# Reciprocals and coefficients of two heads in one operation each, and a ring of six units, in a differential attention layer

**Profiler page.** The page is one execution under the profiler, slowest core; times in us unless marked ns, Lnnn a source line. Parts: engine busy times, 40 slices in busy tenths (PEclk is TensorE's granted clock), DMA queues, the critical chain, the costliest instruction groups (busy, mean ns, idle before and its releaser), DMA issues. The chain is left out here.

```text
span 1068.4 us, 21439 instructions
## 1 busy us (share of the span) xinstructions
PE 926.4 (87%) x6695; PEld 729.5 (68%) x6695; DVE 740.1 (69%) x2630; ACT 650.3 (61%) x1879; POOL 479.2 (45%) x716
## 2 busy tenths in 40 slices
PE   4598998999998738999899999735999999999997
PEld 4477777777775526788666667634776767769987
DVE  3699999999998645565422223654878777786775
ACT  2598988998998514322233332114777777787874
POOL 2277787777767543047400003722521111017994
PEclk9599999999999859999999999867999999999999
DMA  9889979988987049102122222349434633405550
GB/s 214 210 192 172 208 172 190 183 201 182 173 200 159 1 154 348 45 26 104 60 74 90 89 70 79 99 107 210 70 59 57 146 60 55 60 2 168 178 178 30
DMA packets 106094, 135.53 MB, mean 127 GB/s; under 512 B 10176, under 2 KB 79744, under 8 KB 105856
## 3 DMA queue, kind: packets, MB, share of 16 engines
q1 hardware_dynamic: 96208, 119.35, 48.7%
q0 software_dynamic: 3072, 8.39, 2.4%
q10 hardware_dynamic: 6704, 6.43, 1.7%
HBM read 79.87 MB, written 16.52 MB: 90 GB/s over the span
## 5 line engine op out<-in xcount | busy, mean ns | idle before, releaser
L410 ACT ACTIVATE d_Z<-d_Z,d_negmax 128x256 f32<-128x256 f32 x512 | 253.4, 498 | 31.1 <-DVE d_negmax L497 30.2
L497 DVE CUSTOM_DVE_ANT_0 d_Z<-d_scores,d_bias 128x256 f32<-128x256 f32 x512 | 191.0, 410 | 0.0
L237 POOL TENSOR_SCALAR d_second<-d_Z,d_coef,minus_lambda 128x256 f32<-128x256 f32 x256 | 141.2, 561 | 35.0 <-PE d_turned L324 23.9
L322 PE MATMUL d_turned<-ident,d_Z 128*128 128x128 f32 x512 | 129.1, 291 | 1.6 <-POOL d_second L237 1.6
L1686 ACT ACTIVATE p_Z<-p_Z,p_negmax 128x256 f32<-128x256 f32 x256 | 114.7, 500 | 14.9 <-DVE p_negmax L1829 13.9
L324 PE MATMUL d_turned<-ident,d_second 128*128 128x128 f32 x512 | 122.3, 278 | 0.0
L1829 DVE CUSTOM_DVE_ANT_0 p_Z<-p_scores,p_bias 128x256 f32<-128x256 f32 x256 | 97.0, 417 | 21.5 <-PE p_scores L1510 21.5
L764 PE MATMUL r_up<-r_xT,r_Wup 128*128 128x512 f32 x384 | 93.7, 401 | 5.8 <-POOL r_Wdown L681 5.2
L714 POOL DMA_INDIRECT r_each_up<-r_answers,r_spot_i x32 | 33.0, 1031 | 143.6 <-issue 143.3
L410 ACT ACTIVATION_READ_ACCUMULATOR d_Z<-d_Z,d_negmax 128x1 f32 x512 | 96.7, 189 | 0.0
L312 PE MATMUL d_scores<-d_k_st,d_q_st 48*128 48x256 f32 x512 | 65.9, 337 | 33.2 <-DVE d_negmax L497 27.0
(11 more groups left out here) (262 smaller groups left out, 2065.0 us busy)
## 6 DMA issues: line engine op xcount, KB each, us to landing
d_bias<-in_mask_full SPq DMA_DIRECT2D x64, 512.0 KB, 6.7
d_k_st<-d_k_src SPq DMA_DIRECT2D x96, 128.0 KB, 5.7
d_q_st<-d_q_src SPq DMA_DIRECT2D x96, 128.0 KB, 6.6
p_wide<-p_source SPq DMA_DIRECT2D x96, 128.0 KB, 4.6
p_own_raw<-in_L_ffn_w SPq DMA_DIRECT2D x10, 1024.0 KB, 8.3
p_PT<-in_L_ffn_w SPq DMA_DIRECT2D x6, 1024.0 KB, 6.5
r_slots<-r_zeros SPq DMA_DIRECT2D x1, 4992.0 KB, 18.6
r_rows<-r_slots SPq DMA_DIRECT2D x39, 128.0 KB, 2.0
```

Of the source, the lines that this page charges most:

```text
L237: last = nc.gpsimd.tensor_scalar(second[:, v % 2, q, :], Z[:, v % 4, 1, q, :], coef[:, v % 4, q:q + 1], mem["minus_lambda"][:, v % H:v % H ...
L322: nc.tensor.matmul(out, Z[:, u % 4, 0, q, k * P:(k + 1) * P], ident[:], is_transpose=True, start=True, stop=False)
L410: last = nc.scalar.activation(Z[:, u % 4, m, q, :], Z[:, u % 4, m, q, :], ACT.Exp, bias=negmax[:, u % 4, m, q:q + 1], scale=-1.0, accum_ou ...
L497: nc.vector.tensor_tensor_reduce(Z[:, u % 4, m, q, :], psS[u % 2][m][:, q * S:(q + 1) * S], bias[:, u % MASKS, q, :], -1.0, FLT_MAX, ALU.a ...
```

**Timings so far.**

| | before |
|---|---|
| median of 3 runs | 1069.69 us (1069.43 to 1073.84) |
| the profiled execution's time | 1070.14 us |
| its span | 1068.4 us |
| granted TensorE clock, mean share of full | 0.948 |
| busy in the span: TensorE / VectorE / ScalarE / GpSimd | 926.4 / 740.1 / 650.3 / 479.2 us |
| reciprocals L473: busy, mean of one, between 60 and 300 us | 16.2 us, 170 ns (95 of them) |
| coefficients L229: busy, mean of one, between 60 and 300 us | 18.7 us, 197 ns (95 of them) |

**Task.**

```python
s1 = jnp.einsum('bhqd,bhkd->bhqk', q1, k1) * SCALE + attn_mask
s2 = jnp.einsum('bhqd,bhkd->bhqk', q2, k2) * SCALE + attn_mask
attn = jax.nn.softmax(s1, axis=-1) - lam * jax.nn.softmax(s2, axis=-1)
out = jnp.einsum('bhqk,bhkd->bhqd', attn, v)
rms = jnp.sqrt(jnp.mean(out * out, axis=-1, keepdims=True) + EPS)
out = out / rms * rms_scale
out = out * (1.0 - LAMBDA_INIT)
out = out.transpose(0, 2, 1, 3).reshape(b, s, H * DH)
return out @ W_o
```

**Patch.** One reciprocal serves two units, in every even step, and one coefficient product serves two units on GpSimd, which handles unit `u - 2` in step `u` (before: `u - 1`). The ring of score maps, maxima, sums and coefficients grows from four to six units. The transposes and all that follows them come one step later, and three of the tasks of a batch change places.

```diff
-    COPY, WEIGH, LEAVE, SPREAD, GATHER = 3, 7, 7, 8, 9
+    RING, COPY, WEIGH, LEAVE, SPREAD, GATHER = 6, 4, 8, 8, 9, 10
...
-        Z = sb("Z", [P, 4, 2, ST, S])
-        negmax, sums = sb("negmax", [P, 4, 2, ST]), sb("sums", [P, 4, 2, ST])
-        rec, coef = sb("rec", [P, H, 2, ST]), sb("coef", [P, 4, ST])
+        Z = sb("Z", [P, RING, 2, ST, S])
+        negmax, sums = sb("negmax", [P, RING, 2, ST]), sb("sums", [P, RING, 2, ST])
+        rec, coef = sb("rec", [P, H, 2, ST]), sb("coef", [P, RING, ST])
...
-                (8, "K", 2 * b + 3, b + 1), (10, "oT", b - 1, b - 1), (12, "out", b - 1, b - 1),
-                (14, "Q", 2 * b + 3, b + 1)) if 0 <= of < B and 16 * b + i >= 0]
+                (8, "K", 2 * b + 3, b + 1), (10, "Q", 2 * b + 3, b + 1), (12, "oT", b - 1, b - 1),
+                (14, "out", b - 1, b - 1)) if 0 <= of < B and 16 * b + i >= 0]
...
-            n, r = divmod(u - 13 - lag, HALF)
+            n, r = divmod(u - 14 - lag, HALF)
...
-            for u in range(1, UNITS + TAIL):
+            for u in range(2, UNITS + TAIL):
                 b, i = divmod(u, H)
-                v = u - 1
-                if v < UNITS:
-                    pool.wait_ge(rec_ready, v + 1)
-                    nc.gpsimd.tensor_tensor(coef[:, v % 4, :], rec[:, v % H, 1, :], sums[:, v % 4, 0, :], ALU.mult)\
-                        .then_inc(coef_ready, 1)
+                v = u - 2
+                if v < UNITS and v % 2 == 0:
+                    pool.wait_ge(rec_ready, v // 2 + 1)
+                    nc.gpsimd.tensor_tensor(coef[:, v % RING:v % RING + 2, :], rec[:, v % H:v % H + 2, 1, :],
+                                            sums[:, v % RING:v % RING + 2, 0, :], ALU.mult).then_inc(coef_ready, 1)
...
             def recip(u):
-                dve.wait_ge(exp_ready, u + 1)
-                nc.vector.reciprocal(rec[:, u % H], sums[:, u % 4]).then_inc(rec_ready, 1)
+
+                dve.wait_ge(exp_ready, u + 2)
+                nc.vector.reciprocal(rec[:, u % H:u % H + 2], sums[:, u % RING:u % RING + 2]).then_inc(rec_ready, 1)
...
-                    wait(dve, turned, u - 3)
+                    wait(dve, turned, u - RING + 1)
...
-                        if m == 0 and u:
-                            recip(u - 1)
+                        if m == 0 and u and u % 2 == 0:
+                            recip(u - 2)
                 elif u == UNITS:
-                    recip(u - 1)
+                    recip(u - 2)
```

More of the change, by code:

```diff
@@ L233, in _ @@
                         pool.wait_ge(mem["lam_ready"], 6)
-                    pool.wait_ge(coef_ready, v + 1)
+                    pool.wait_ge(coef_ready, v // 2 + 1)
                     wait(pool, turned, v - 1)
                     for q in range(ST):
-                        last = nc.gpsimd.tensor_scalar(second[:, v % 2, q, :], Z[:, v % 4, 1, q, :],
-                                                       coef[:, v % 4, q:q + 1], mem["minus_lambda"][:, v % H:v % H + 1],
+                        last = nc.gpsimd.tensor_scalar(second[:, v % 2, q, :], Z[:, v % RING, 1, q, :],
+                                                       coef[:, v % RING, q:q + 1], mem["minus_lambda"][:, v % H:v % H + 1],
                                                        ALU.mult, ALU.mult)
@@ L321, in turn @@
                         out = psT[u % 2][:, k * S + q * P:k * S + (q + 1) * P]
-                        nc.tensor.matmul(out, Z[:, u % 4, 0, q, k * P:(k + 1) * P], ident[:], is_transpose=True,
+                        nc.tensor.matmul(out, Z[:, u % RING, 0, q, k * P:(k + 1) * P], ident[:], is_transpose=True,
                                          start=True, stop=False)
@@ L409, in _ @@
                             act.wait_ge(shifted, 4 * u + 2 * m + q + 1)
-                            last = nc.scalar.activation(Z[:, u % 4, m, q, :], Z[:, u % 4, m, q, :], ACT.Exp,
-                                                        bias=negmax[:, u % 4, m, q:q + 1], scale=-1.0,
-                                                        accum_out=sums[:, u % 4, m, q:q + 1])
+                            last = nc.scalar.activation(Z[:, u % RING, m, q, :], Z[:, u % RING, m, q, :], ACT.Exp,
+                                                        bias=negmax[:, u % RING, m, q:q + 1], scale=-1.0,
+                                                        accum_out=sums[:, u % RING, m, q:q + 1])
                     last.then_inc(exp_ready, 1)
@@ L497, in _ @@
                             nc.vector.tensor_tensor_reduce(
-                                Z[:, u % 4, m, q, :], psS[u % 2][m][:, q * S:(q + 1) * S], bias[:, u % MASKS, q, :],
-                                -1.0, FLT_MAX, ALU.add, ALU.min, negmax[:, u % 4, m, q:q + 1]).then_inc(shifted, 1)
-                        if m == 0 and u:
-                            recip(u - 1)
+                                Z[:, u % RING, m, q, :], psS[u % 2][m][:, q * S:(q + 1) * S], bias[:, u % MASKS, q, :],
+                                -1.0, FLT_MAX, ALU.add, ALU.min, negmax[:, u % RING, m, q:q + 1]).then_inc(shifted, 1)
+                        if m == 0 and u and u % 2 == 0:
+                            recip(u - 2)
                 elif u == UNITS:
-                    recip(u - 1)
+                    recip(u - 2)
                 if (u - GATHER) % 4 == 0 and 0 <= u - GATHER < UNITS:
```

**After the run.** The kernel needs nearly the same time, 0.46% more.

| | before | changed |
|---|---|---|
| median of 10 runs | 1070.39 us (1068.43 to 1074.28) | 1075.98 us (1073.55 to 1079.12) |
| the profiled execution's time | 1070.14 us | 1078.57 us |
| its span | 1068.4 us | 1076.8 us |
| the last addition to the residual in the first attention layer begins | 384.95 us | 388.84 us |
| one batch of 16 units, from one normalising of the input rows (L443) to the next on VectorE, TensorE's granted clock at its higher level throughout | 40.71 us | 41.26 us |

The ratio of the times is 1.0046, with a 95% interval from 1.0028 to 1.0065: the kernel became 3.0 to 7.0 us slower, where 3.0 us faster had been forecast. The profiled execution of the changed kernel lies at the long end of its ten runs.

A forecast was written before the change was run, and what follows sets the result against it. VectorE was taken as the bound; -5.1 us (reciprocals) + 1.1 (end of the stage) + 1.0 (new waits) = -3.0 us. Forecast 1066.7 us, 8 times in 10 between 1063.0 and 1070.5.

The forecast's parts named there:

- The bound: VectorE, busy for 99.86 of 100 us between 100 and 200 us; only work taken off it shortens the stage.
- The saving: On VectorE, 64 of 128 reciprocals removed at about 0.08 us each, 5.1 us in all.
- the reciprocal of eight columns: On VectorE, a reciprocal over eight columns instead of four was counted as costing nothing more.
- the deeper ring: The deeper ring was to keep waits for the transposes as loose as before.
- 1 us of new waits in all: VectorE's allowance around GpSimd's inverse roots, its stretch beside the chain of products and roots holding one task fewer: 1 us.
- The end of the stage: Last two heads' coefficients come together, so the last but one's second product no longer runs ahead: about 1.1 us lost.
- The strongest way to a slower kernel: Roots and second products pile up on GpSimd; VectorE loses 9.6 us, about 1076 us; slower by over 0.5%: chance 0.10.

**Why the prediction was wrong.**

**The main cause.** The kernel was to become 3.0 us faster and became 5.6 us slower. In the profiles the first attention layer ends 3.89 us later, and this part is explained here; the rest arises behind the layer (see What stays open). The change put everything behind the transposes one step later, but left the projections in the even steps. The product of four heads with V, 1.07 us of TensorE, thereby moved from steps without such a task into steps with one (up to 1.67 us). With the projections and the other fixed tasks one step later as well, and nothing else altered, the kernel took 1068.5 us instead of 1076.0, the layer ended 6.3 us sooner than in the changed kernel, and a batch (16 of the 128 units) took 40.32 us instead of 41.26. With only the product with V and what follows it moved into those steps, in the kernel before, it took 1081.4 us, and a batch went from 40.71 to 41.64 us. With the pairing taken out of the change and all else kept, a batch took 41.20 us. So this meeting of two works in one step of TensorE costs 0.49 us per batch in waits and lost overlap, and 0.93 or 0.94 us where it also puts the normalising of the next batch beside GpSimd's second product.

**The bound was right.** VectorE was said to be the bound, and that only work taken off it counts. Where the meeting was undone, it was busy for 99.90 of 100 us, and a batch took 0.39 us less than before, out of the 0.52 us that the paired reciprocals save in it. Part of the rest went to the scaling by the inverse root, which now ran beside a second product of GpSimd in one of two cases and took 0.22 us more.

**The saving was right, and its size a little high.** The prediction took 0.08 us for each reciprocal left out, 5.1 us for 64. The rows that it names give a little more, 0.09 to 0.11 us (0.43 less 0.34 or 0.32), and over a batch a reciprocal measured 0.09 us (1.45 us for 16). But the eight left out are worth only 0.52 us in a batch (1.45 to 0.93), which is 0.065 us each and 4.2 us for 64: the reciprocal of eight columns takes 0.20 us instead of 0.17, which had been counted as nothing. In the kernel whose projections had moved along, the whole layer ended 2.45 us sooner than before (382.50 against 384.95 us), near the 3.0 us that had been forecast, and the kernel took 2.0 us less by the ratio of the times (0.9981).

**The step that failed** was the sentence that the deeper ring keeps waits for the transposes as loose as before, with 1 us of new waits in all. It looked at the buffers of the scores and not at the step numbers. Between 60 and 300 us alone VectorE waited 1.7 us for transposes and 1.9 us for inverse roots, against 0.3 us and none before. It waits 0.28 us per batch for a transpose: the step with the projection of Q and the product with V runs 2.60 us from the projection to the next scores, 1.81 us before. The late transposes also hold GpSimd back, as its second product has only two buffers; it waited 30.0 us for them between 60 and 300 us, 11.9 before, so the inverse roots came 0.35 us late once in a batch. With four buffers there that one wait vanished and the batch took 40.81 us, so about half of the loss passes through this short ring. The wait for the transpose and the slow normalising stayed. The kernel still took 1074.9 us, most of the rest being lost behind the layer.

**A term that the sum did not have** is the normalising of the next batch: two operations of VectorE that span 0.73 us before and 1.10 us in the changed kernel, since GpSimd's second product now runs beside them. With everything of the change but the pairing, the normalising took 0.73 us, and the kernel still 1075.9 us, so the loss does not need it. But the pairing is not the only way to it: with only the product with V moved it spanned 1.06 us. With the normalising moved to where GpSimd is idle it took 0.73 us, but uncovered a wait of 0.77 us for an inverse root, and the kernel took 1084.9 us. So the 0.37 us are part of the balance of a batch, and no run separates what they alone are worth.

**The end of the stage** was put at 1.1 us, because the second product of the last head but one no longer runs ahead. The layer's lag behind the kernel before grew from 2.84 us at the 117th unit's first shift to 3.89 us at its last addition, 1.05 us. That the size agrees is in part luck: without the pairing, and so without the reason given, the lag grew by 0.46 us there as well (2.34 to 2.80).

**The strongest way to a slower kernel** was GpSimd, with 0.6 us lost in each half batch and 1076 us. The time came out there, but not by that way: roots and products piling up on GpSimd cost 0.35 us once in a batch, and what held GpSimd back was TensorE.

**What stays open.** The first attention layer ends 3.9 us later in the profiled execution, which as a whole took 8.4 us longer than that of the kernel before; the medians differ by 5.6 us. The other 4.5 us of the profiled difference arose in the shared feed-forward, whose instructions are the same. Its windows show it, of the kernel before:

```profile
409.00:472.00 63.00, 56.76 (x335) 45.94 (x336) 34.78 (x66) 22.22 (x33) 6.79 (x7) 1.00 0.36 125
```

and of the changed kernel:

```profile
413.00:480.00 67.00, 60.92 (x332) 48.31 (x333) 34.21 (x64) 22.31 (x34) 6.62 (x7) 0.92 0.33 117
```

The value behind the five busy times is the granted TensorE clock: the higher of its two levels (2.4 GHz) throughout before, and a mean of 0.92, so with stretches at 1.2 GHz, in the changed kernel. Between the same two SiLU operations at the ends of this stretch the lag grows from 3.81 us (416.93 against 413.12) to 8.39 us (482.38 against 473.99). There are three such stretches, and each begins within 3 us after TensorE had waited about 2 us for VectorE. The kernel before has the same waits and keeps its clock. The second of them, in the timeline of TensorE, changed and before:

```profile
441.40 4.91 PE L732 MATMUL r_spare<-r_xT,r_Wr 128*8 128x512 f32 x14 [2.07 <-DVE r_xT L984]
```

```profile
436.03 3.86 PE L731 MATMUL r_spare<-r_xT,r_Wr 128*8 128x512 f32 x16 [2.08 <-DVE r_xT L983]
```

It is not the changed kernel's alone. The five other runs whose layer ended later than before, by 2.3 to 85.3 us, lost 4.9 to 5.6 us behind it in their profiles, with a mean clock of 0.92 in the same stretch; the run with the tasks one step later, whose layer ended 2.45 us sooner, lost 1.4 us at 0.97. The loss does not grow with the delay, and why the clock falls after these waits in some kernels and not in others, no run here shows. The ten times of the changed kernel spread over 5.6 us and go with the clock: at a mean clock of 0.942 or 0.943 over the whole execution they are 1077.4 to 1079.1 us, at 0.947 they are 1073.6 to 1073.7 us. The kernel before, at the same 0.947, took 1069.9 to 1071.4 us in five executions. The 2.2 to 3.8 us between them are near the layer's 3.9 us.

**What to carry to other kernels.**

In a loop in which every engine does its part of a unit some steps later, a constant of delay also decides which works share a step: where a stage moves by an odd number of steps and the fixed tasks stay, count each engine's work in each step anew. Move together whatever is spaced by step numbers, and look for the short rings (here two buffers) that carry one engine's unevenness to the next. Where one engine is full for the whole stage, as VectorE was here, a saving on it counts only as long as the other engines do not make it wait: the same paired reciprocals went with a batch of 41.26 us in one placing of the tasks and of 40.32 us in the other.

**What the runs showed of the hardware.**

A VectorE operation with a single tensor input can be slowed by GpSimd. In the changed kernel the two normalising operations begin during the second product, in the timeline of both engines:

```profile
202.26 1.13 POOL L237 TENSOR_SCALAR d_second<-d_Z,d_coef,minus_lambda 128x256 f32<-128x256 f32 x2
...
202.43 1.10 DVE L443 TENSOR_SCALAR d_xn<-x,d_mv,d_rstd 128x256 f32<-128x256 f32 x2
```

In the kernel before they begin beside the end of an inverse root of GpSimd, and span 0.73 us:

```profile
201.27 0.73 DVE L443 TENSOR_SCALAR d_xn<-x,d_mv,d_rstd 128x256 f32<-128x256 f32 x2
```

This holds over the runs: between 60 and 300 us the two operations span 1.06 to 1.10 us wherever they begin 0.17 to 0.21 us after a second product, 0.82 us in the one case where they begin 0.52 us after it, and 0.72 to 0.74 us where they begin 0.83 us after it, beside a root or beside nothing. GpSimd can be the loser as well. In the kernel before, a second product that begins 0.08 us after a scaling by the inverse root on VectorE takes 1.29 us instead of the usual 1.09 to 1.13:

```profile
204.76 0.41 DVE L521 TENSOR_TENSOR d_ON<-d_O,d_rms 128x256 f32<-128x256 f32 x1
...
204.84 1.29 POOL L237 TENSOR_SCALAR d_second<-d_Z,d_coef,minus_lambda 128x256 f32<-128x256 f32 x2
```

In both cases the engine that began second lost, VectorE 0.37 us and GpSimd 0.16 to 0.20 us.

The Trainium skill, page "SBUF — State Buffer", section "Who interferes with whom", says that VectorE and GpSimd share a pair of ports, that `tensor_scalar` on VectorE can take it in a two-port mode, and that whoever issues first then makes the other wait for the whole instruction. The normalising, a `tensor_scalar` that began second and lost, agrees with the order; which mode it ran in, and whether it waited for a whole instruction, these records do not show.

Beyond that, the granted clock fell in a stretch in which TensorE is busy for 60.92 of 67 us, after waits of only some 2 us (2.07 us in the line above), while the kernel before kept 1.00 through the same waits.
